# One graph layer on one core: the second half of the source spread behind the low sums, the node indicator scaled on ScalarE, the high mean products ahead of the low mean, and the gathered rows added right behind the reciprocal

## The chip, the cores and the metric

The kernel runs on one core of a Trainium2 chip. The metric is the device time of one execution in microseconds (us). Engines are called by their usual names, with the profile's short ones beside them: TensorE (PE, its weight loads PEld), VectorE (DVE), ScalarE (ACT), GpSimd (POOL) and SyncE (SP), which issues transfers.

## The reference, cut to what matters

The layer works on N = 50,000 nodes with D = 256 features and E = 75,000 edges (src, dst), of which 50,000 are self loops.

```
h    = concat(x[src], x[dst])
msgs = silu(h @ W1.T + b1) @ W2.T + b2
agg  = segment_sum(msgs, src) ; cnt = segment_sum(1, src) ; agg = agg / (cnt + 1e-8)
gi = agg @ w_ih.T + b_ih ;  gh = x @ w_hh.T + b_hh
r = sigmoid(i_r + h_r) ; z = sigmoid(i_z + h_z) ; n = tanh(i_n + r * h_n)
x_new = (1 - z) * n + z * x
out = layernorm(x + (gamma * (x_new - mu) / sqrt(var + 1e-5) + beta))
```

## The kernel before

The program has two stages. The first computes for all nodes the two halves of h @ W1.T: xa_rows (the source half, kept as a high and a low part, so that two fp32r products together have more precision than one) and xb_rows (the destination half plus b1), and sorts the edges into a table of at most two rounds per tile. W2 is folded into w_ih, as wc. The second stage is what this change touches. It walks over NT = 391 tiles of 128 nodes.

For one tile c, the second stage does this. GpSimd gathers the destination rows of its edges (got). TensorE spreads the tile's source rows (part) over its edges with one-hot matrices (sel_t) into the PSUM bank b_pre. VectorE adds both (L1111, pre). ScalarE takes silu twice, once rounded (msg_h) and once full (msg), and GpSimd subtracts them (L1285, msg_l). TensorE sums the messages of each node into bank b_sum: `sum_high` (L970), which carries two extra columns of ones and so counts the edges, and `sum_low` (L975). VectorE reads the count: an indicator min(count, 1) goes to the tile mean (L1165), count + 1e-8 to inv (L1166), and its reciprocal follows (L1170). ScalarE scales the sum by it (L1070, `scale_sum`). TensorE transposes the mean (L983, `transpose_mean`), ScalarE copies it rounded (L1018, mh), and VectorE takes the rest (L1097, ml). TensorE then adds the products of the mean to the gates (`input_gates`: a bias product L989, four high and two low products, and the same again for the candidate). The products of x itself are `hidden_gates` and `hidden_candidate`. ScalarE takes tanh of the gates (L1041, trz), VectorE makes the candidate's input (L1127, L1134), ScalarE the candidate (L1065), GpSimd subtracts it from x (L1279, diff), and VectorE goes on: L1140 and L1146 (new state xn), its statistics, L1181 (gamma), L1188 (`add_beta`, xbeta = x + beta) and L1196 (`residual`, o_sb). ScalarE writes the normed result (L1077).

The order on each engine is written out by hand. `run(engine, stages, lo, hi)` walks over steps c and calls, in the order of the list, each stage for tile c + offset. Six steps stand in a hardware loop (XS = 6), so each engine takes a branch once in six tiles. Between engines there are only semaphores. An engine takes its instructions in order, and a `wait_ge` stops it and all behind it. On GpSimd every third tile has an extra copy (L1264, fetch_slot). b_sum and the transposed mean share one bank, so `sum_high` of the next tile waits for ml.

Of the kernel before, what the change touches and what calls it, by code (L numbers as in the profile page):

```python
# [29 lines left out]
ALU = mybir.AluOpType  # L30
ACT = mybir.ActivationFunctionType
AX = mybir.AxisListType

P = 128
# [24 lines left out]
XS = 6  # L59
# [8 lines left out]
def build(nc, x, src, dst, W1, b1, W2, b2, w_ih, w_hh, b_ih, b_hh, gamma, beta, out):  # L68
    ctx = ExitStack()
    with ctx:  # L70
# [582 lines left out]
        with ExitStack() as tmp:  # L653
# [219 lines left out]
            with nc.Block() as block:  # L873
# [36 lines left out]
                def _(pe):  # L910
# [13 lines left out]
                    def split_product(bank, high, low, weight, a, z, first, last, put=False):  # L924


                        n = 0
                        for left, right in ((high, weight[0]), (high, weight[1]), (low, weight[0])):
                            for k in range(KC):
                                mm = nc.tensor.matmul(bank, left(k), right[:, k, a:z], start=first and n == 0, stop=last and n == 5,  # L930
                                                      skip_group_check=put)
                                n += 1
                        return mm
# [18 lines left out]
                    def spread_sources(u, c):  # L952

                        pe.wait_ge(a_loaded[c % AS], 16 * (XS // AS) * u + 16 * (c // AS + 1))
                        pe.wait_ge(S["selt_copied"], XS * u + (c + 1))
                        if c >= 1:
                            pe.wait_ge(S["pre_ready"], XS * u + c)
                        for r in range(FAST):
                            nc.tensor.matmul(b_pre[:, r * D:(r + 1) * D], sel_t[:, c % 3, r * P:(r + 1) * P], part[:, c % AS, 0, :], start=True, stop=False)  # L959
                            last = nc.tensor.matmul(b_pre[:, r * D:(r + 1) * D], sel_t[:, c % 3, r * P:(r + 1) * P], part[:, c % AS, 1, :], start=False, stop=True)  # L960
                        last.then_inc(S["pre_done"], 1)
# [43 lines left out]
                    with pe.If(rounds["PE"] <= FAST):  # L1005
                        run(pe, ((-1, transpose_mean), (0, hidden_gates), (-1, input_gates), (0, sum_high), (1, spread_sources), (0, sum_low),
                                 (0, hidden_candidate), (2, transposes)), -2, NT + 1)
                    with pe.Else():
                        in_turn(pe, (transposes, spread_sources, hidden_gates, sum_high, sum_low, further,
                                     transpose_mean, hidden_candidate, input_gates), further)  # L1010

                @block.scalar
                def _(act):
# [53 lines left out]
                    def scale_sum(u, c):  # L1067

                        act.wait_ge(S["inv_done"], 2 * XS * u + (2 * c + 2))
                        nc.scalar.activation(mean[:, c % 2, 0:D], b_sum[:, 0:D], ACT.Copy, scale=inv[:, 1, c % 2:c % 2 + 1]).then_inc(S["mean_ready"], 1)  # L1070
# [23 lines left out]
                def _(dve):  # L1094
# [148 lines left out]
                    with dve.If(rounds["DVE"] <= FAST):  # L1243
                        run(dve, ((0, add_destinations), (-1, mean_low), (-5, shift_row), (-4, residual_stats), (-4, residual_stats_there),
# [3 lines left out]
                                  (-1, add_beta), (-3, residual)), -2, NT + 5)  # L1248
# [126 lines left out]
```

## Time and profile before

| | before |
|---|---|
| median of 3 runs | 3469.62 us (3468.83 to 3478.26) |
| the profiled execution's own time | 3457.55 us |
| its span, first to last instruction | 3455.9 us |
| PE busy, share of the span | 3379.8 us, 98% |
| DVE busy | 3175.2 us, 92% |
| ACT busy | 2407.3 us, 70% |
| POOL busy | 2619.2 us, 76% |

Busy time is the time in which the profile shows an instruction on the engine. Instructions overlap at their ends: the next one often starts before the one before it has left the engine. So what an instruction takes of its engine's time is the distance from its start to the next start where nothing waits, which is less than its duration. The first stage lasts to about 900 us, the second from there to the end.

### The profile page before, as it was taken

The page shows a single profiled execution, that of the slowest core. Times are in us where ns is not written, and L with a number is a line of the kernel's source. Part 1 is how long each engine was busy: PE and PEld are TensorE (multiplying, and loading weights), DVE is VectorE, ACT ScalarE, POOL GpSimd, SP SyncE. Part 2 cuts the span into 40 slices and gives each one's busy share as a digit, 9 for nine tenths or more (in the row PEclk, how much of TensorE's full clock was granted, in tenths as well). Part 3 has the DMA queues.
Part 4 walks back from the last instruction along what each step waited for, and adds up shares of the span by engine and source line. Part 5 has one row for each costly group of instructions (what it writes and reads, how often), then busy time and mean ns, then how long its engine had stood idle before and what let it go on. Part 6 is the DMA issues. An engine that isn't in the chain of part 4 may idle for free.

```text
span 3455.9 us, 90607 instructions
## 1 busy us (share of the span) xinstructions
PE 3379.8 (98%) x22746; PEld 2976.2 (86%) x22747; DVE 3175.2 (92%) x10589; ACT 2407.3 (70%) x5982; POOL 2619.2 (76%) x3189
## 2 busy tenths in 40 slices
PE   6999999999899999999999999999999999999998
PEld 5888888888688888888888888888888888888887
DVE  5888888888599999999999999999999999999998
ACT  4666666666477777777777777777777777777776
POOL 3666666666588878888888788887888888888886
PEclk9999999999999999999999999999999999999999
DMA  5666666666444443434344444443444444444442
GB/s 173 235 241 240 237 233 238 240 239 234 162 121 123 123 123 120 126 120 126 120 126 120 125 120 125 120 125 121 123 123 121 125 122 124 122 124 122 124 121 86
DMA packets 271311, 517.70 MB, mean 150 GB/s; under 512 B 55334, under 2 KB 157766, under 8 KB 258856
## 3 DMA queue, kind: packets, MB, share of 16 engines
q1 hardware_dynamic: 214984, 414.38, 37.0%
q0 software_dynamic: 56288, 102.89, 10.0%
q8 instruction: 14, 0.23, 0.0%
q14 instruction: 25, 0.20, 0.0%
HBM read 311.44 MB, written 205.62 MB: 150 GB/s over the span
## 4 chain that ended last, share of the span: by engine, by line
PE 71%; issue 1%; DVE 1%; POOL 1%; ACT 0%; DMA 0%; SPq 0%; POOLq 0%; DVEq 0%; ACTq 0%
PE bank L930 47%; PE bank L983 6%; PE bank L975 3%; PE bank L970 3%; PE bank L960 3%; PE bank L959 3%; PE bank L989 3%; PE bank L919 2%; PE bank L991 1%; PE bank L921 1%; POOL sb_got L1272 0%; POOL sb_msg_l L1285 0%; DMA sb_part<-xa_rows 0%; POOL sb_rstd L1305 0%; DVE sb_o_sb L1196 0%
## 5 line engine op out<-in xcount | busy, mean ns | idle before, releaser
L1272 POOL DMA_INDIRECT sb_got<-xb_rows,sb_slot x782 | 794.4, 1016 | 195.8 <-issue 192.9
L630 POOL DMA_INDIRECT edge_table<-sb_pay,sb_index x586 | 575.3, 982 | 196.2 <-issue 189.2
L930 PE MATMUL bank<-sb_whh,sb_xh 128*128 128x512 f32 (+1 forms) x3128 | 711.5, 349 | 0.0
L930 PE MATMUL bank<-sb_wc,sb_mh 128*128 128x512 f32 (+1 forms) x3128 | 679.1, 339 | 0.0
L930 PEld LDWEIGHTS bank<-sb_wc,sb_mh 128*128 128x128 f32 x3128 | 507.3, 188 | 75.1
L1285 POOL TENSOR_TENSOR sb_msg_l<-sb_msg,sb_msg_h 128x512 fp32r<-128x512 f32 x391 | 536.1, 1371 | 37.4 <-ACT sb_msg L1034 25.6
L930 PEld LDWEIGHTS bank<-sb_whh,sb_xh 128*128 128x128 f32 x3128 | 478.5, 189 | 35.8
L1065 ACT ACTIVATE sb_cand<-sb_cand_in 128x256 f32<-128x256 f32 x391 | 164.3, 420 | 378.8 <-DVE sb_cand_in L1134 378.8
L930 PE MATMUL bank<-sb_whh,sb_xl 128*128 128x512 f32 (+1 forms) x1564 | 403.3, 339 | 0.0
L930 PE MATMUL bank<-sb_wc,sb_ml 128*128 128x512 f32 (+1 forms) x1564 | 401.7, 338 | 0.0
L1279 POOL TENSOR_TENSOR sb_diff<-sb_xs,sb_cand 128x256 f32<-128x256 f32 x391 | 284.7, 728 | 131.0 <-ACT sb_cand L1065 131.0
L1018 ACT ACTIVATE sb_mh<-bank 128x384 fp32r<-128x384 f32 x391 | 192.5, 492 | 258.6 <-PE bank L983 258.6
L1196 DVE SCALAR_TENSOR_TENSOR sb_o_sb<-sb_g_sb,sb_rstd,sb_xbeta 128x256 f32<-128x256 f32 x391 | 329.2, 842 | 0.0
L1305 POOL TENSOR_TENSOR sb_rstd<-sb_arg,sb_columns 128x2 f32<-128x2 f32 (+1 forms) x393 | 284.6, 724 | 30.7
L548 DVE CUSTOM_DVE_ANT_0 sb_scratch<-bank,sb_onehot 128x392 f16<-128x392 f32 x586 | 304.3, 555 | 0.0
L930 PEld LDWEIGHTS bank<-sb_wc,sb_ml 128*128 128x128 f32 x1564 | 267.3, 188 | 35.8
L930 PEld LDWEIGHTS bank<-sb_whh,sb_xl 128*128 128x128 f32 x1564 | 268.5, 189 | 34.0
L494 ACT ACTIVATE sb_rows<-bank 128x256 f32<-128x256 f32 x391 | 150.5, 385 | 211.4 <-PE bank L408 211.4
L408 PE MATMUL bank<-sb_w1b,sb_xt_high 128*128 128x256 f32 x1564 | 297.2, 312 | 0.0
L561 DVE TENSOR_TENSOR sb_parts<-bank,sb_parts 128x256 fp32r<-128x256 f32 x391 | 165.8, 424 | 114.2 <-ACT sb_parts L501 105.4
L1111 DVE TENSOR_TENSOR sb_pre<-bank,sb_got 128x512 f32<-128x512 f32 x391 | 264.8, 677 | 2.9 <-PE bank L960 2.9
L1031 ACT ACTIVATE sb_msg_h<-sb_pre 128x512 fp32r<-128x512 f32 x391 | 252.6, 646 | 0.1
(149 smaller groups left out, 9338.8 us busy)
## 6 DMA issues: line engine op xcount, KB each, us to landing
sb_part<-xa_rows SPq DMA_DIRECT2D x390, 256.0 KB, 3.1
xa_rows<-sb_parts SPq DMA_DIRECT2D x97, 1024.0 KB
sb_xs<-in_x_dram SPq DMA_DIRECT2D x390, 128.0 KB, 2.0
out_dram<-sb_out_sb SPq DMA_DIRECT2D x390, 128.0 KB, 2.3
sb_x<-in_x_dram SPq DMA_DIRECT2D x97, 512.0 KB
xb_rows<-sb_rows SPq DMA_DIRECT2D x97, 512.0 KB, 2.7
sb_got<-xb_rows,sb_slot POOLq DMA_INDIRECT x782, 3.6
edge_table<-sb_pay,sb_index POOLq DMA_INDIRECT x586
```

The source lines that it names most:

```text
L408: last = nc.tensor.matmul(row_bank[q % 2][:, 0:D], xt[:, q % 2, d, :], w[:, d, :], start=False, stop=(n == 5), skip_group_check=True)
L548: nc.vector.tensor_tensor_reduce(out=scratch[:, half, :], in0=rank_bank[half][:, 0:NW], in1=onehot[:, q, half, :], scale=1.0, scalar=0.0, ...
L630: pool.indirect_dma_start(table, bass.IndirectOffsetOnAxis(ap=index[:, c % 2, n:n + 1], axis=0), pay[:, c % 2, n:n + 1], None, bounds_chec ...
L930: mm = nc.tensor.matmul(bank, left(k), right[:, k, a:z], start=first and n == 0, stop=last and n == 5, skip_group_check=put)
L983: last = nc.tensor.transpose(b_mean[:, k * P:(k + 1) * P], mean[:, c % 2, k * P:(k + 1) * P], ident[:, :])
L1031: nc.scalar.activation(msg_h[:, c % 2, :, 0:D], rows_of_pre, ACT.Silu).then_inc(S["silu_h_done"], 1)
L1111: nc.vector.tensor_tensor(pre[:, c % 2, :], b_pre[:, :], got[:, c % 3, :], ALU.add).then_inc(S["pre_ready"], 1)
L1196: nc.vector.scalar_tensor_tensor(out=o_sb[:, c % 3, :], in0=g_sb[:, c % 2, :], scalar=rstd[:, c % 3, 0:1], in1=xbeta[:, c % 3, :], op0=ALU ...
L1272: pool.indirect_dma_start(got[:, c % 3, r * D:(r + 1) * D], None, xb_rows, bass.IndirectOffsetOnAxis(ap=slot[:, (c // GROUP) % 2, r, c % G ...
L1279: nc.gpsimd.tensor_tensor(diff[:, c % 2, :], xs[:, c % XS, :], cand[:, c % 2, :], ALU.subtract).then_inc(S["diff_done"], 1)
L1285: nc.gpsimd.tensor_tensor(msg_l[:, c % 2, :, :], msg[:, :, :], msg_h[:, c % 2, :, 0:D].bitcast(F32), ALU.subtract).then_inc(S["msg_l_done" ...
L1305: nc.gpsimd.tensor_tensor(rstd[:, c % 3, k], arg[:, c % 3, k], columns[:, 0:2][:, k], ALU.pow).then_inc(S["rstd_done"], 1)
```

## The change

On TensorE, `spread_sources` (four products) becomes `spread_first` and `spread_second` (two products each), and the second stands behind `sum_low`. `input_gates` waits for mh at its start, and for ml only ahead of the two low products of the gates. On ScalarE, `scale_sum` copies 258 columns in place of 256, so the indicator (count times 1 / (count + 1e-8)) comes from it, and it takes over the wait for mt_done. On VectorE the instruction that made the indicator is gone, and `add_destinations` stands behind `inverse`, for the next tile, ahead of `add_beta` and `residual`.

```diff
-    def split_product(bank, high, low, weight, a, z, first, last, put=False):
+    def split_product(bank, high, low, weight, a, z, first, last, put=False, low_there=None):
         n = 0
         for left, right in ((high, weight[0]), (high, weight[1]), (low, weight[0])):
+            if left is low and low_there:
+                pe.wait_ge(*low_there)
...
-    def spread_sources(u, c):
+    def spread_first(u, c):
         pe.wait_ge(a_loaded[c % AS], 16 * (XS // AS) * u + 16 * (c // AS + 1))
         pe.wait_ge(S["selt_copied"], XS * u + (c + 1))
         if c >= 1:
             pe.wait_ge(S["pre_ready"], XS * u + c)
-        for r in range(FAST):
...
+        spread(c, 0)
+
+    def spread_second(u, c):
+        spread(c, 1).then_inc(S["pre_done"], 1)
...
     def input_gates(u, c):
-        pe.wait_ge(S["ml_done"], XS * u + (c + 1))
+        pe.wait_ge(S["mh_done"], XS * u + (c + 1))
...
-        split_product(b_rz[c % 2][:, :], *mean_parts(c), wc, 0, 2 * D, False, True).then_inc(S["rz_done"], 1)
+        split_product(b_rz[c % 2][:, :], *mean_parts(c), wc, 0, 2 * D, False, True,
+                      low_there=(S["ml_done"], XS * u + (c + 1))).then_inc(S["rz_done"], 1)
...
-    (0, sum_high), (1, spread_sources), (0, sum_low), (0, hidden_candidate), (2, transposes)
+    (0, sum_high), (1, spread_first), (0, sum_low), (1, spread_second), (0, hidden_candidate), (2, transposes)
...
     def scale_sum(u, c):
         act.wait_ge(S["inv_done"], 2 * XS * u + (2 * c + 2))
-        nc.scalar.activation(mean[:, c % 2, 0:D], b_sum[:, 0:D], ACT.Copy, scale=inv[...]).then_inc(S["mean_ready"], 1)
+        if c >= 2:
+            act.wait_ge(S["mt_done"], XS * u + (c - 1))
+        nc.scalar.activation(mean[:, c % 2, 0:D + 2], b_sum[:, 0:D + 2], ACT.Copy, scale=inv[...]).then_inc(S["mean_ready"], 1)
...
     def number(u, c):
         dve.wait_ge(S["sum_done"], XS * u + (c + 1))
-        if c >= 2:
-            dve.wait_ge(S["mt_done"], XS * u + (c - 1))
-        nc.vector.tensor_scalar(mean[:, c % 2, 2 * P:2 * P + 2], b_sum[:, D:D + 2], 1.0, None, ALU.min)
...
-    run(dve, ((0, add_destinations), (-1, mean_low), ...
-              (0, number), (0, inverse), (-1, add_beta), (-3, residual)), -2, NT + 5)
+    run(dve, ((-1, mean_low), ...
+              (0, number), (0, inverse), (1, add_destinations), (-1, add_beta), (-3, residual)), -2, NT + 5)
```

On TensorE, between the transposed mean of one tile and that of the next, the rows from `sum_high` on stood like this (L970 is sum_high, L959 and L960 the spread, L975 sum_low, L930 hidden_candidate):

```order
L970 MATMUL bank<-sb_msg_h,sb_sel 128x258 x2
L959 MATMUL bank<-sb_part,sb_sel_t 128x256
L960 MATMUL bank<-sb_part,sb_sel_t 128x256
L959 MATMUL bank<-sb_part,sb_sel_t 128x256
L960 MATMUL bank<-sb_part,sb_sel_t 128x256
L975 MATMUL bank<-sb_msg_l,sb_sel 128x256 x2
L930 MATMUL bank<-sb_whh,sb_xh 128x256 x4
L930 MATMUL bank<-sb_whh,sb_xl 128x256 x2
```

In the changed kernel, at the same place (L976 is sum_high, L966 and L967 the spread, L981 sum_low, L932 hidden_candidate):

```order
L976 MATMUL bank<-sb_msg_h,sb_sel 128x258 x2
L966 MATMUL bank<-sb_part,sb_sel_t 128x256
L967 MATMUL bank<-sb_part,sb_sel_t 128x256
L981 MATMUL bank<-sb_msg_l,sb_sel 128x256 x2
L966 MATMUL bank<-sb_part,sb_sel_t 128x256
L967 MATMUL bank<-sb_part,sb_sel_t 128x256
L932 MATMUL bank<-sb_whh,sb_xh 128x256 x4
L932 MATMUL bank<-sb_whh,sb_xl 128x256 x2
```

The two low sums have moved ahead of two of the four spread products; all else stands as before.

On VectorE, from the candidate's input of a tile to the low mean, the rows before were these (L1134 candidate_input, L1165 the indicator, L1166 and L1170 the reciprocal, L1188 add_beta, L1196 residual, L1111 add_destinations, L1097 mean_low):

```order
L1134 SCALAR_TENSOR_TENSOR sb_cand_in<-sb_u_sb,bank 128x256
L1165 TENSOR_SCALAR sb_mean<-bank 128x2
L1166 TENSOR_SCALAR sb_inv<-bank 128x1
L1170 RECIPROCAL sb_inv<-sb_inv 128x1
L1188 TENSOR_TENSOR sb_xbeta<-sb_xs,bank 128x256
L1196 SCALAR_TENSOR_TENSOR sb_o_sb<-sb_g_sb,sb_rstd,sb_xbeta 128x256
L1111 TENSOR_TENSOR sb_pre<-bank,sb_got 128x512
L1097 TENSOR_TENSOR sb_ml<-bank,sb_mh 128x256
```

In the changed kernel they are these (L1143, L1172, L1176, L1120, L1194, L1202 and L1106 in the same roles, without the indicator):

```order
L1143 SCALAR_TENSOR_TENSOR sb_cand_in<-sb_u_sb,bank 128x256
L1172 TENSOR_SCALAR sb_inv<-bank 128x1
L1176 RECIPROCAL sb_inv<-sb_inv 128x1
L1120 TENSOR_TENSOR sb_pre<-bank,sb_got 128x512
L1194 TENSOR_TENSOR sb_xbeta<-sb_xs,bank 128x256
L1202 SCALAR_TENSOR_TENSOR sb_o_sb<-sb_g_sb,sb_rstd,sb_xbeta 128x256
L1106 TENSOR_TENSOR sb_ml<-bank,sb_mh 128x256
```

The indicator is gone, and the sum of the gathered rows stands two places earlier, ahead of xbeta and o_sb.

## Rows read from the trace of the kernel before

**Rows 1.** The page, busy us by engine over the span.

```profile
PE 3379.8 (98%) x22746; PEld 2976.2 (86%) x22747; DVE 3175.2 (92%) x10589; ACT 2407.3 (70%) x5982; POOL 2619.2 (76%) x3189
```

**Rows 2.** Busy us by stretch: PE, PEld, DVE, ACT, POOL; clock, DMA share, GB/s.

```profile
960.00:3400.00 2440.00, 2433.96 (x15612) 2138.97 (x15611) 2352.07 (x7612) 1814.18 (x4185) 1966.79 (x2412) 1.00 0.41 123
```

**Rows 3.** Groups by line, 1000 to 3400 us: count, busy us, mean ns, idle before.

```profile
L1196 DVE SCALAR_TENSOR_TENSOR sb_o_sb<-sb_g_sb,sb_rstd,sb_xbeta 128x256 f32<-128x256 f32 x375 | 317.0, 845 | 0.0
...
L1285 POOL TENSOR_TENSOR sb_msg_l<-sb_msg,sb_msg_h 128x512 fp32r<-128x512 f32 x374 | 513.7, 1373 | 25.4 <-ACT sb_msg L1034 14.1
```

**Rows 4.** Timeline of PE: start us, duration us, line, count in the row.

```profile
2008.56 0.55 PE L983 MATMUL bank<-sb_ident,sb_mean 128*128 128x128 f32 x3
...
2013.30 0.28 PE L959 MATMUL bank<-sb_part,sb_sel_t 128*128 128x256 f32 x1
2013.41 0.28 PE L960 MATMUL bank<-sb_part,sb_sel_t 128*128 128x256 f32 x1
2013.53 0.40 PE L975 MATMUL bank<-sb_msg_l,sb_sel 128*128 128x256 f32 x2
...
2014.49 0.38 PE L919 MATMUL bank<-sb_ident,sb_xs 128*128 128x128 f32 x2
2014.70 0.28 PE L921 MATMUL bank<-sb_ident,sb_sel 128*128 128x128 f16 x2
2014.96 0.55 PE L983 MATMUL bank<-sb_ident,sb_mean 128*128 128x128 f32 x3
```

**Rows 5.** Timeline of ACT over the same tile.

```profile
2009.15 0.49 ACT L1018 ACTIVATE sb_mh<-bank 128x384 fp32r<-128x384 f32 x1 [0.64 <-PE bank L983]
...
2011.60 0.42 ACT L1053 ACTIVATE sb_sel<-sb_sel 128x256 fp32r<-128x256 f16 x1
2011.90 0.61 ACT L1047 ACTIVATE bank<-sb_n_wide 128x512 f32<-128x512 f32 x1
2012.43 0.60 ACT L1041 ACTIVATE sb_trz<-bank 128x512 f32<-128x512 f32 x1
2013.99 0.42 ACT L1065 ACTIVATE sb_cand<-sb_cand_in 128x256 f32<-128x256 f32 x1 [0.96 <-DVE sb_cand_in L1134]
2014.43 0.48 ACT L1070 ACTIVATE sb_mean<-bank,sb_inv 128x256 f32<-128x256 f32 x1
```

**Rows 6.** Timeline of DVE over the same tile.

```profile
2013.08 0.42 DVE L1127 SCALAR_TENSOR_TENSOR sb_u_sb<-sb_trz,bank 128x256 f32<-128x256 f32 x1
2013.54 0.42 DVE L1134 SCALAR_TENSOR_TENSOR sb_cand_in<-sb_u_sb,bank 128x256 f32<-128x256 f32 x1
2013.97 0.16 DVE L1165 TENSOR_SCALAR sb_mean<-bank 128x2 f32<-128x2 f32 x1
2014.05 0.15 DVE L1166 TENSOR_SCALAR sb_inv<-bank 128x1 f32<-128x1 f32 x1
2014.23 0.17 DVE L1170 RECIPROCAL sb_inv<-sb_inv 128x1 f32<-128x1 f32 x1
2014.31 0.42 DVE L1188 TENSOR_TENSOR sb_xbeta<-sb_xs,bank 128x256 f32<-128x256 f32 x1
2014.65 0.85 DVE L1196 SCALAR_TENSOR_TENSOR sb_o_sb<-sb_g_sb,sb_rstd,sb_xbeta 128x256 f32<-128x256 f32 x1
2015.42 0.68 DVE L1111 TENSOR_TENSOR sb_pre<-bank,sb_got 128x512 f32<-128x512 f32 x1
2016.07 0.42 DVE L1097 TENSOR_TENSOR sb_ml<-bank,sb_mh 128x256 fp32r<-128x256 f32 x1
```

**Rows 7.** Timeline of POOL and, at 2004.94, of DVE beside it.

```profile
2004.93 1.48 POOL L1285 TENSOR_TENSOR sb_msg_l<-sb_msg,sb_msg_h 128x512 fp32r<-128x512 f32 x1
...
2004.94 0.42 DVE L1146 SCALAR_TENSOR_TENSOR sb_xn<-sb_zd,sb_cand 128x256 f32<-128x256 f32 x1
...
2011.85 1.21 POOL L1285 TENSOR_TENSOR sb_msg_l<-sb_msg,sb_msg_h 128x512 fp32r<-128x512 f32 x1
...
2014.49 0.73 POOL L1279 TENSOR_TENSOR sb_diff<-sb_xs,sb_cand 128x256 f32<-128x256 f32 x1 [0.34 <-ACT sb_cand L1065]
```

More of the change, by code:

```diff
@@ L957, in spread_sources, with spread @@
                             pe.wait_ge(S["pre_ready"], XS * u + c)
-                        for r in range(FAST):
-                            nc.tensor.matmul(b_pre[:, r * D:(r + 1) * D], sel_t[:, c % 3, r * P:(r + 1) * P], part[:, c % AS, 0, :], start=True, stop=False)
-                            last = nc.tensor.matmul(b_pre[:, r * D:(r + 1) * D], sel_t[:, c % 3, r * P:(r + 1) * P], part[:, c % AS, 1, :], start=False, stop=True)
-                        last.then_inc(S["pre_done"], 1)
+                        spread(c, 0)
+                    def spread_second(u, c):
+                        spread(c, 1).then_inc(S["pre_done"], 1)
+                    def spread(c, r):
+                        nc.tensor.matmul(b_pre[:, r * D:(r + 1) * D], sel_t[:, c % 3, r * P:(r + 1) * P], part[:, c % AS, 0, :], start=True, stop=False)
+                        return nc.tensor.matmul(b_pre[:, r * D:(r + 1) * D], sel_t[:, c % 3, r * P:(r + 1) * P], part[:, c % AS, 1, :], start=False, stop=True)
                     def sum_high(u, c):
@@ L1005, in _ @@
                     with pe.If(rounds["PE"] <= FAST):
-                        run(pe, ((-1, transpose_mean), (0, hidden_gates), (-1, input_gates), (0, sum_high), (1, spread_sources), (0, sum_low),
+                        run(pe, ((-1, transpose_mean), (0, hidden_gates), (-1, input_gates), (0, sum_high), (1, spread_first), (0, sum_low), (1, spread_second),
                                  (0, hidden_candidate), (2, transposes)), -2, NT + 1)
                     with pe.Else():
-                        in_turn(pe, (transposes, spread_sources, hidden_gates, sum_high, sum_low, further,
+                        in_turn(pe, (transposes, spread_first, spread_second, hidden_gates, sum_high, sum_low, further,
                                      transpose_mean, hidden_candidate, input_gates), further)
@@ L1069, in scale_sum @@
                         act.wait_ge(S["inv_done"], 2 * XS * u + (2 * c + 2))
-                        nc.scalar.activation(mean[:, c % 2, 0:D], b_sum[:, 0:D], ACT.Copy, scale=inv[:, 1, c % 2:c % 2 + 1]).then_inc(S["mean_ready"], 1)
+                        if c >= 2:
+                            act.wait_ge(S["mt_done"], XS * u + (c - 1))
+                        nc.scalar.activation(mean[:, c % 2, 0:D + 2], b_sum[:, 0:D + 2], ACT.Copy, scale=inv[:, 1, c % 2:c % 2 + 1]).then_inc(S["mean_ready"], 1)
                     def second_norm(u, c):
@@ L1243, in _ @@
                     with dve.If(rounds["DVE"] <= FAST):
-                        run(dve, ((0, add_destinations), (-1, mean_low), (-5, shift_row), (-4, residual_stats), (-4, residual_stats_there),
+                        run(dve, ((-1, mean_low), (-5, shift_row), (-4, residual_stats), (-4, residual_stats_there),
                                   (-2, gated_difference), (-4, residual_moments), (2, select), (-2, new_state), (1, x_low),
@@ L1247, in _ @@
                                   (-1, reset_gate), (-1, candidate_input), (0, number), (0, inverse),
-                                  (-1, add_beta), (-3, residual)), -2, NT + 5)
+                                  (1, add_destinations), (-1, add_beta), (-3, residual)), -2, NT + 5)
                     with dve.Else():
```

## The prediction, on record before the result was known

> **What bounds the kernel now.** I read the page first, then the busy times by stretch, the groups by line, and last the timelines of the four engines over one tile. The page shows PE at 98% and DVE at 92% [rows 1], and between 960 and 3400 us PE shows 2434 of 2440 us at full clock [rows 2]. Read so, PE would have nothing to give. But a PE row's end is modelled, so a short wait hides under it, and I look at starts instead. The second stage passes one tile in about 2400 / 374 = 6.42 us, by the count of L1285 over 2400 us [rows 3]; the tile in the timelines takes 14.96 - 8.56 = 6.40 [rows 4].
>
> In that tile PE starts its two small transposes L921 at 2014.70 and the transposes of the mean L983 at 2014.96. Two L921 should take little: the two L919 ahead, which are twice as wide in bytes, take 14.70 - 14.49 = 0.21 together, so two L921 are done after 0.1 to 0.2 and L983 could start from about 14.81 to 14.91 [rows 4]. The first of them also has no work to overlap its weight load with, which costs some hundredths more. I put PE's wait at 0.2 us in a tile (bounds 0.05, the shorter gap alone, and 0.26, all of 14.70 to 14.96): PE unhindered would turn in about 6.2 us, not 6.4.
>
> What it waits for is a ring that I can follow link by link. PE L983 at 8.56; ACT copies mh at 9.15 and then works without a gap until trz, which starts at 12.43 and ends at 13.03 [rows 5]; DVE starts u at 13.08, cand_in at 13.54 (it needs u whole), the indicator at 13.97, inv at 14.05, the reciprocal at 14.23, ending 14.40 [rows 6]; ACT scales the mean at 14.43, ending 14.91 [rows 5]; PE transposes at 14.96 [rows 4]. Each link starts within 0.03 to 0.06 of the one before it. The ring is 6.40 us, the whole tile. PE's load, DVE's load and POOL's load are each shorter. So what counts is only what lies on this ring.
>
> **The change, part by part.**
>
> *Spread split.* Two spread products go behind sum_low. They take 13.53 - 13.30 = 0.23 [rows 4], so sum_low ends 0.23 earlier. That matters because the indicator at 13.97 starts just after sum_low's end, 13.53 + 0.40 = 13.93. VectorE itself would have been ready sooner: a 256-wide instruction gives way to the next after 0.34 (14.31 to 14.65), so at 13.54 + 0.34 = 13.88 [rows 6]. This part brings 0.09. The add of the gathered rows now needs the second spread, which ends where sum_low's second product ended, 13.93; it is wanted at 14.14 or later (below), so nothing is lost.
>
> *The indicator goes.* It takes 14.05 - 13.97 = 0.08 of the ring [rows 6]. With both: inv at 13.88, reciprocal 0.18 later at 14.06, ending 14.23, and 0.03 on, 14.26, the scaling could start, 0.17 earlier than now. But ACT is still in the candidate, which cannot move: it starts at 13.99 behind cand_in. The nearest rows for how soon ACT passes on are L1053, with the same 0.42 duration, and L1047 behind it: 11.90 - 11.60 = 0.30 [rows 5]. So the scaling starts at 14.29, and the gain is 14.43 - 14.29 = 0.14, not 0.17. Bounds: 0.17, if ACT passes on as fast as the reciprocal arrives, and 0.01, if the candidate has to end first (14.41 in place of 14.43). I take 0.12, near the row of the same duration and a little under it, as the tiles at the loop's turn carry an extra that this does not touch. Two more columns are two of 258 and cost nothing that the rows can tell. The wait for mt_done that moves to ScalarE is for a transpose two tiles ago. It is passed while the candidate runs; if it were taken after the wait for inv it would cost some hundredths, which the margin below holds. Behind it stand the copy mh and all of ScalarE's tile.
>
> *High products ahead of ml.* Before, the first product of the mean waited for ml. ml starts as mh ends (16.07, where mh, one tile after 9.15, ends at 15.55 + 0.49) and takes 0.42 [rows 5, 6], so it is whole some 1.5 us after L983's start. PE has the rest of its transposes and six 512-wide hidden products to do first, which take about as long. What is won lies between 0 and 0.1 us of PE's time in a tile, and PE's time is not the ring: I count zero. The cover is PE's slack of 0.2; if that is used up, it is worth up to 39 us.
>
> *The add of the gathered rows moves.* It leaves the total of DVE unchanged but for the residual. The residual takes 0.85 in this tile and 845 ns on average [rows 3, 6], twice an instruction of its width. It starts at 14.65 inside POOL's diff, 14.49 to 15.22 [rows 7], and ends at 15.50, 0.28 after diff ends. I read that as: it does not move until diff is over. Behind the add (0.60 by the starts 15.42 and 16.07 less its wait) it starts at 14.06 + 0.08 + 0.60 + 0.34 = 15.08, with 0.1 more if the three waits of the add, which had a long instruction to hide under, are now seen. Diff then ends at the old time, so the residual ends near 15.5 as before, but the 0.63 us add is no longer behind it: mean_low could start near 15.4 and finds mh at 15.54 + 0.49 less the gain, near 15.9. VectorE gains half a microsecond of room in each tile. It lies ahead of mean_low, where ACT sets the time. So nothing on the ring; what it does buy is safety for the links behind ml. The gathered rows and the part rows are loaded more than a tile ahead, and remain so.
> The Trainium skill, page "SBUF — State Buffer", section "Who interferes with whom", says that a Vector instruction with two SBUF inputs and a GpSimd one that reads SBUF exclude each other, and that the first to start keeps the ports for its whole length. This case's residual agrees (0.28 us after diff's end). By that rule the add, with one input in PSUM, is free to run beside diff, and the sum stays as it is.
>
> *Sum.* 0.12 us on a ring that is run 388 times (391 tiles less the filling) is 47 us. Against it stands one cost. In every third tile POOL ends msg_l late, at 11.85 + 1.21 = 13.06 [rows 7], 0.47 ahead of sum_low's start at 13.53; sum_low's weights are loaded some 0.11 earlier (one product, 13.41 to 13.53), at 13.42. That load now moves to 13.19, and POOL, which hangs on the candidate, moves nearer by 0.12: a margin near zero, with a wait of up to 0.1 in a third of the tiles. PE still has some 0.08 of slack then. I charge 3 us. So -44 us: the profiled execution goes from 3457.55 to about 3414, and the median, which stood 12 us above the profiled one, from 3469.6 to 3425.
>
> **The rivals.**
>
> *PE or the inverse sets the end, more is gained.* If ACT takes the mean as soon as inv is there, the gain is 0.17 x 388 = 66 us, 3404. Past 0.20 in a tile PE's own work bounds, 78 us, 3392: nothing can be better. For it: ScalarE does pass on before its durations end (L1047 to L1041 0.53 for 0.61). Against: the row with the same duration gives 0.30. Chance 0.2.
>
> *The gain is taken by a new wait.* ACT takes the mean after the candidate is whole (gain 0.01), or msg_l holds sum_low in most tiles and PE comes late to L983. For it: the margin of near zero just worked out. Against: only each third tile is late, and PE has slack. 0.03 to 0.06 of gain is left, 3446 to 3458; in the extreme 3466. Chance 0.15.
>
> *Slower: msg_l blocks the new state.* POOL's msg_l starts at 2004.93 and DVE's xn, with two SBUF inputs, at 2004.94. xn takes its usual 0.42, and msg_l takes 1.48, not the 1.21 of the tile where it starts later [rows 7]. So xn wins this tie, and msg_l is stretched. By the mean of 1.373 this happens in (1.373 - 1.21) / 0.27 = 0.6 of the tiles [rows 3, 7]. Were msg_l to win, xn would wait some 1.2 us; DVE has 0.15 or less to spare ahead of u, so a tile would cost 1.05. The change decides it if it moves msg_l ahead of xn by a few hundredths more. For 0.6 x 388 = 233 tiles that is +245, 3670; some 45 flipped tiles eat up all the gain, and 55 make it slower by more than 10 us. For it: the margin is a hundredth. Against: both hang on mh (msg_l by ScalarE's unbroken row, xn by ml), which the change leaves alone, and POOL itself comes later against mh, not earlier. Chance 0.1.
> The rule of that page would have given msg_l the ports already now, since it started first; here the row goes the other way, and the row decides. By the rule the change adds nothing either, as the order of the two starts stays.
>
> **How the numbers follow.** Forecast 3425, chance 0.55, its own range 3412 to 3438; more gained 3392 to 3410, 0.2; gain mostly taken 3440 to 3466, 0.15; slower 0.1. The range 3396 to 3454 leaves out the slower case and the ends of the others, about 0.2. What this kernel's runs can tell from no change is 0.3%, some 10 us: faster is 0.55 + 0.2 + 0.09 = 0.84, same 0.06, slower 0.10.
>
> **What would show it.** Right: L983 starts nearer behind L921 but still late by some hundredths; the mean's scaling starts 0.30 behind the candidate's start; inv starts 0.34 behind cand_in; the mean's transposes follow each other in about 6.28; the residual's mean falls from 845 ns toward 450 to 600, and idle time appears on DVE ahead of mean_low; msg_l's mean stays near 1.37 us and xn's at 0.42. Wrong: the scaling 0.42 behind the candidate; a PE wait ahead of the low sums in all tiles; xn with durations over 1 us; a wait of DVE's add for the second spread.

## The result and the profile after

The changed kernel took 3456.92 us (median of 5 runs, 3446.71 to 3458.78) against 3469.7 us before (5 runs, 3468.83 to 3478.26). The ratio is 0.9945, with a 95% interval of 0.9924 to 0.9967. It is faster by 13 us where 45 were forecast, and it lies 3 us above the top of the range, 3454.

The page by engine, over a span of 3455.6 us, answers to [rows 1]:

```profile
PE 3354.5 (97%) x22746; PEld 2985.8 (86%) x22747; DVE 3040.9 (88%) x10198; ACT 2368.5 (69%) x5982; POOL 2579.8 (75%) x3189
```

PE is no busier, DVE has lost 134 us of busy time, and the span is that of the kernel before. (The profiled execution, 3457.28 us, is by chance as long as the one profiled before, 3457.55 us, whose median lies 12 us higher.)

Was the ring wrong? The timelines of one tile answer to [rows 4 to 6]. Columns: start us, duration us, engine, line, operation, and the wait ahead of it in brackets. First PE:

```profile
2011.56 0.27 PE L921 MATMUL bank<-sb_ident,sb_sel 128*128 128x128 f16 x2
2011.70 0.55 PE L989 MATMUL bank<-sb_ident,sb_mean 128*128 128x128 f32 x3
```

then ACT:

```profile
2010.86 0.42 ACT L1072 ACTIVATE sb_cand<-sb_cand_in 128x256 f32<-128x256 f32 x1 [0.97 <-DVE sb_cand_in L1143]
2011.19 0.46 ACT L1079 ACTIVATE sb_mean<-bank,sb_inv 128x258 f32<-128x258 f32 x1
2012.28 0.49 ACT L1025 ACTIVATE sb_mh<-bank 128x384 fp32r<-128x384 f32 x1 [0.64 <-PE bank L989]
```

and DVE:

```profile
2010.41 0.42 DVE L1143 SCALAR_TENSOR_TENSOR sb_cand_in<-sb_u_sb,bank 128x256 f32<-128x256 f32 x1
2010.75 0.15 DVE L1172 TENSOR_SCALAR sb_inv<-bank 128x1 f32<-128x1 f32 x1
2010.93 0.16 DVE L1176 RECIPROCAL sb_inv<-sb_inv 128x1 f32<-128x1 f32 x1
2011.10 0.69 DVE L1120 TENSOR_TENSOR sb_pre<-bank,sb_got 128x512 f32<-128x512 f32 x1
...
2012.04 0.48 DVE L1202 SCALAR_TENSOR_TENSOR sb_o_sb<-sb_g_sb,sb_rstd,sb_xbeta 128x256 f32<-128x256 f32 x1
2012.81 0.42 DVE L1106 TENSOR_TENSOR sb_ml<-bank,sb_mh 128x256 fp32r<-128x256 f32 x1 [0.29 <-ACT sb_mh L1025]
```

The ring has done what it was asked. inv starts 0.34 behind the candidate's input, the scaling 0.33 behind the candidate (0.44 before), and the transposes of the mean 0.14 behind L921's start, not 0.26. VectorE waits for mh, with time to spare. In the same trace, mean transposes follow each other in 6.27 us in four of the six places of the loop (6.39 before). I measure this from the start of L989's first weight load to the next, over 360 tiles.

But the mean over the 360 tiles is 6.408 us, against 6.409 before. Thirty-one of them last 7.49 us. One begins with the very transposes at 2011.70. Here is what VectorE does in it:

```profile
2013.72 0.47 DVE L1149 SCALAR_TENSOR_TENSOR sb_zd<-sb_trz,sb_diff 128x256 f32<-128x256 f32 x1
2014.11 0.17 DVE L1214 BATCH_NORM_AGGREGATE sb_mv<-sb_stats 128x2 f32<-128x6 f32 x1
2014.20 1.76 DVE L1128 TENSOR_SCALAR sb_sel<-sb_lane,sb_slot 128x128 f16<-128x128 f16 x2
2014.50 1.69 DVE L1155 SCALAR_TENSOR_TENSOR sb_xn<-sb_zd,sb_cand 128x256 f32<-128x256 f32 x1
2016.12 0.41 DVE L1112 TENSOR_TENSOR sb_xl<-bank,sb_xh 128x256 fp32r<-128x256 f32 x1
```

and GpSimd, which answers to [rows 7]:

```profile
2011.36 0.73 POOL L1285 TENSOR_TENSOR sb_diff<-sb_xs,sb_cand 128x256 f32<-128x256 f32 x1 [0.35 <-ACT sb_cand L1072]
2012.04 0.19 POOL L1270 COPY sb_slot<-sb_slots 128x12 int32 x1
2012.40 1.02 POOL L1278 DMA_INDIRECT sb_got<-xb_rows,sb_slot  x1 [0.18 <-issue]
2013.73 0.96 POOL L1278 DMA_INDIRECT sb_got<-xb_rows,sb_slot  x1 [0.31 <-issue]
2014.70 1.20 POOL L1291 TENSOR_TENSOR sb_msg_l<-sb_msg,sb_msg_h 128x512 fp32r<-128x512 f32 x1
```

The two selects, which take 0.38 to 0.51 together in the other tiles, take 1.76: the second ends at 15.96, just after msg_l at 15.90. The new state xn, usually 0.42, takes 1.69 behind it. VectorE stood still while msg_l ran. ScalarE, whose next step needs the selects, names it in the table of waits (engine, line, what it waited for: us in total, times, longest):

```profile
ACT sb_sel L1060 <- DVE sb_sel L1128: 36.8, 32, 1.2
PEld bank L989 <- ACT sb_mean L1079: 33.1, 32, 1.0
```

31 tiles by 7.49 - 6.27 = 1.22 us are 38 us. The forecast of 3425 plus 38 is 3463; without these tiles the profiled execution would have taken about 3419. All 31 stand in one of the six places of the loop, a tile with GpSimd's copy of the slots (I call these copy tiles); of the 60 tiles in that place, 29 have no such wait. The runs of the changed kernel spread over 12 us (3446.71 to 3458.78); whether the number of long tiles differs from run to run, no trace shows.

Why now? In a copy tile of the kernel before, msg_l started 11.85 - 8.56 = 3.29 us after the mean's transposes [rows 4, 7]. Here it is 14.70 - 11.70 = 3.00. GpSimd has moved up, since the copy takes 0.19. Before, it took 390 ns in each of 125 tiles, as this group by line of the kernel before shows (count, busy us, mean ns):

```profile
L1264 POOL COPY sb_slot<-sb_slots 128x12 int32 x125 | 48.8, 390 | 0.0
```

It had started while the residual, itself held by diff, was still running. In that same tile of the kernel before:

```profile
2008.26 0.86 DVE L1196 SCALAR_TENSOR_TENSOR sb_o_sb<-sb_g_sb,sb_rstd,sb_xbeta 128x256 f32<-128x256 f32 x1
2008.78 0.39 POOL L1264 COPY sb_slot<-sb_slots 128x12 int32 x1
```

In the changed kernel the residual starts as diff ends, at 2012.04, and the copy beside it gets through first. The second gather then starts at 13.73, with zd's start at 13.72; zd takes 0.47, not 0.42, the selects come 0.05 late, and the second one runs into the end of the gather's issue (14.69) and msg_l (14.70) behind it.

This holds in one of the two places of the loop that have a copy. In the other the residual starts first, and the copy still waits for its end:

```profile
2032.19 0.48 DVE L1202 SCALAR_TENSOR_TENSOR sb_o_sb<-sb_g_sb,sb_rstd,sb_xbeta 128x256 f32<-128x256 f32 x1
2032.27 0.46 POOL L1270 COPY sb_slot<-sb_slots 128x12 int32 x1
```

There msg_l starts 3.37 us after the mean's transposes (3.38 before), and no tile is long in this way. In three of the four places without a copy msg_l has moved back, to 2.93 to 2.95 from 2.76; in the fourth it stands at 2.91 as before.

### The profile page after: what moved, and what is told of

The parts are those of the page before. It is cut to its first block, busy times and chain, and to the rows that moved or that the text cites. A ratio compares the mean times of both kernels' runs of the same rounds, so it can differ in the third digit from the quotient of the medians.

```text
span 3455.6 us, 90153 instructions
## 1 busy us (share of the span) xinstructions
PE 3354.5 (97%) x22746; PEld 2985.8 (86%) x22747; DVE 3040.9 (88%) x10198; ACT 2368.5 (69%) x5982; POOL 2579.8 (75%) x3189
## 4 chain that ended last, share of the span: by engine, by line
PE 64%; DVE 4%; issue 2%; ACT 1%; POOL 1%; DMA 0%; SPq 0%; ACTq 0%; DVEq 0%; POOLq 0%
PE bank L932 43%; PE bank L989 5%; PE bank L981 2%; PE bank L967 2%; PE bank L966 2%; PE bank L976 2%; PE bank L995 2%; PE bank L919 2%; DVE sb_sel L1128 2%; PE bank L998 1%; PE bank L921 1%; ACT sb_mh L1025 1%; DVE sb_stats L1160 0%; ACT sb_mean L1079 0%; DVE sb_cand_in L1143 0%
## 5 line engine op out<-in xcount | busy, mean ns | idle before, releaser
L932 PE MATMUL bank<-sb_whh,sb_xh 128*128 128x512 f32 (+1 forms) x3128 | 711.6, 350 | 0.0
L932 PE MATMUL bank<-sb_wc,sb_mh 128*128 128x512 f32 (+1 forms) x3128 | 682.1, 340 | 0.0
L932 PEld LDWEIGHTS bank<-sb_wc,sb_mh 128*128 128x128 f32 x3128 | 507.4, 188 | 88.8
L1291 POOL TENSOR_TENSOR sb_msg_l<-sb_msg,sb_msg_h 128x512 fp32r<-128x512 f32 x391 | 510.0, 1304 | 25.8 <-ACT sb_msg L1041 12.9
L932 PEld LDWEIGHTS bank<-sb_whh,sb_xh 128*128 128x128 f32 x3128 | 479.4, 189 | 41.3 <-issue 5.1
L932 PE MATMUL bank<-sb_wc,sb_ml 128*128 128x512 f32 (+1 forms) x1564 | 401.8, 338 | 0.0
L932 PE MATMUL bank<-sb_whh,sb_xl 128*128 128x512 f32 (+1 forms) x1564 | 400.6, 337 | 0.0
L932 PEld LDWEIGHTS bank<-sb_wc,sb_ml 128*128 128x128 f32 x1564 | 266.9, 188 | 36.5
L932 PEld LDWEIGHTS bank<-sb_whh,sb_xl 128*128 128x128 f32 x1564 | 266.6, 188 | 33.5
L1106 DVE TENSOR_TENSOR sb_ml<-bank,sb_mh 128x256 fp32r<-128x256 f32 x391 | 166.2, 425 | 141.1 <-ACT sb_mh L1025 141.1
L1120 DVE TENSOR_TENSOR sb_pre<-bank,sb_got 128x512 f32<-128x512 f32 x391 | 270.4, 692 | 4.7 <-PE bank L967 3.3
```

Source lines behind the costliest of these rows:

```text
L1120: nc.vector.tensor_tensor(pre[:, c % 2, :], b_pre[:, :], got[:, c % 3, :], ALU.add).then_inc(S["pre_ready"], 1)
L1291: nc.gpsimd.tensor_tensor(msg_l[:, c % 2, :, :], msg[:, :, :], msg_h[:, c % 2, :, 0:D].bitcast(F32), ALU.subtract).then_inc(S["msg_l_done" ...
```

## The experiments

Times are medians; a ratio is to the kernel before as measured beside it, with its 95% interval. The kernel before moved between these comparisons: 3463.3 in the first group of four, 3470.3 in the second group (add back, indicator, no split), 3480.9 in the last two. These ran on different chips (14 for the first group, 7 for the second, then 5 and 6), so times are best compared within a group.

### What shuts VectorE out: the selects with fp32 input

```diff
-  nc.vector.tensor_scalar(sel16[:, c % 3, r, :], lane16[:, :], ...
+  nc.vector.tensor_scalar(sel16[:, c % 3, r, :], lane[:, :], ...
```

> The changed kernel with the two selects reading the lane numbers as fp32 in place of fp16 (same values, same output type). In the changed kernel 31 tiles between 1080 and 3400 us last 7.49 us, not 6.28: in them the second select lasts 1.62 us and the new state xn 1.69 us, both until msg_l on GpSimd ends. Theory A: the select is the one that is shut out, by the fast mode in which it runs with fp16 on both sides, and xn only queues behind it. Then with fp32 input no tile is long, a select takes longer (0.3 us and more), and the time falls by about 31 x 1.2 = 37 us to 3412 to 3425. Theory B: xn is shut out, as it has two inputs in SBUF. Then the long tiles stay, near 30, and the time stays at 3445 to 3460.

Measured: 3758.41 us, ratio 1.0847 (1.0809 to 1.0886). Both theories miss by 300 us. The groups by line (count, busy us, mean ns), 1000 to 3400 us:

```profile
L1155 DVE SCALAR_TENSOR_TENSOR sb_xn<-sb_zd,sb_cand 128x256 f32<-128x256 f32 x335 | 458.3, 1368 | 0.0
L1128 DVE TENSOR_SCALAR sb_sel<-sb_lane,sb_slot 128x128 f16<-128x128 f32 x668 | 167.8, 301 | 0.0
```

Of 360 tiles, xn lasts over 0.9 us in 286, and the select in 3 of them. One such tile, VectorE first:

```profile
1998.11 0.56 DVE L1128 TENSOR_SCALAR sb_sel<-sb_lane,sb_slot 128x128 f16<-128x128 f32 x2
1998.59 1.47 DVE L1155 SCALAR_TENSOR_TENSOR sb_xn<-sb_zd,sb_cand 128x256 f32<-128x256 f32 x1
```

and GpSimd:

```profile
1998.58 1.20 POOL L1291 TENSOR_TENSOR sb_msg_l<-sb_msg,sb_msg_h 128x512 fp32r<-128x512 f32 x1
```

So both are open to it. The select is long in 3 tiles, where the fp16 one was in 31, which is half of what theory A said. That the fast mode is the reason is not shown: the edit also moves the rows (two fp32 selects start 0.17 us apart, two fp16 ones 0.14), and the fp32 select still meets the gather. In 25 tiles the first of the pair lasts 0.49 to 0.50 us in place of 0.25 and ends 0.05 behind the end of the second gather's issue.

The slower selects bring xn 0.07 us later, and then xn itself, with its two inputs in SBUF, loses to msg_l. In the tile shown msg_l starts 0.01 ahead of it. In most, 175 of the long ones, xn's row starts 0.08 to 0.16 ahead of msg_l's, while the second gather is still being issued; 34 tiles with such a lead get through. This is the rival "msg_l blocks the new state", at 286 of 360 tiles: 3758 lies 339 us above the 3419 of the kernel with early selects, 1.2 us for each long tile, where the rival's price was 1.05. The Trainium skill, page "SBUF — State Buffer", section "Who interferes with whom", names both kinds as contenders, tensor_scalar in a fast mode and two inputs in SBUF. The rows agree with that. They agree less with its rule that the first to start wins. In the changed kernel the second select starts 0.36 to 0.39 before msg_l and loses, and in the kernel before xn starts up to 0.014 after msg_l and wins in all of 177 tiles. By these rows the start that the profile shows is not the moment at which it is settled who goes first.

### When it happens: the copy ahead of diff

```diff
-  (-2, roots), (-4, last_roots), (-1, differ), (4, fetch_slot)), -4, NT + 5)
+  (-2, roots), (-4, last_roots), (4, fetch_slot), (-1, differ)), -4, NT + 5)
```

> The changed kernel with GpSimd's copy of the slots (every third tile) ahead of diff, in time in which GpSimd waited 0.35 us, not behind it. All long tiles were tiles with that copy, where it held up the two gathers by 0.09 us, so that the second gather's issue ended 2.99 us after the transposes of the mean began and not 2.90. Theory A (the race hangs on where the second gather ends): no long tile, 3412 to 3425. Theory B (the race hangs on something else in the step, such as the turn of the loop): long tiles stay in the same place, 3445 to 3460.

Measured: 3491.59 us, ratio 1.0073 (1.0056 to 1.0090), worse, against both theories:

```profile
ACT sb_sel L1060 <- DVE sb_sel L1128: 72.8, 63, 1.2
```

It doubled the waits, and it tells more than the success would have. In the changed kernel the two places of the loop with a copy differed: in one the second gather started 2.03 us after the mean's transposes and 31 of 60 tiles were long, in the other 2.40 and none were. With the copy early, the second of these places has its gather at 2.04, and 51 of its 60 tiles are long; the first has it at 2.02, and 11 of 60 are. In three of the places without a copy, at 1.94 to 1.96, none of 180 is, and none in the fourth. So a tile can become long where the second gather starts at 2.02 to 2.04, just at or behind the start of zd (2.02): no tile of these two kernels with a start outside that strip is. Within it the recorded starts do not tell which way a tile goes. Of the 41 tiles of the changed kernel with a start at 2.026 to 2.033, 31 are long, and what tips the others is open. 62 long tiles at 1.22 us over 3419 make 3495, and 3492 was measured.

### The cure: the selects 0.4 us earlier

```diff
-  (-4, residual_stats), (-4, residual_stats_there), (-2, gated_difference), (-4, residual_moments), (2, select), (-2, new_state)
+  (-4, residual_stats), (2, select), (-4, residual_stats_there), (-2, gated_difference), (-4, residual_moments), (-2, new_state)
```

> The changed kernel with the selects 0.4 us earlier on VectorE, between the statistics of the residual and the wait for them, ahead of the gated difference. Theory A (select meets the end of the second gather's issue and the start of msg_l): it now runs in the gap between the two gathers, no long tile, 3410 to 3425. Theory B (xn is what is shut out): xn still starts near msg_l, about 0.1 us earlier than before, so long tiles become fewer or stay, 3425 to 3460.

Measured: 3418.79 us (3417.93 to 3420.47), ratio 0.9870 (0.9854 to 0.9887). The groups by line:

```profile
L1155 DVE SCALAR_TENSOR_TENSOR sb_xn<-sb_zd,sb_cand 128x256 f32<-128x256 f32 x380 | 162.4, 427 | 0.0
L1128 DVE TENSOR_SCALAR sb_sel<-sb_lane,sb_slot 128x128 f16<-128x128 f16 x756 | 155.7, 248 | 0.0
```

No select and no xn is long. In its timeline the selects run between the statistics and zd:

```profile
2005.66 0.40 DVE L1128 TENSOR_SCALAR sb_sel<-sb_lane,sb_slot 128x128 f16<-128x128 f16 x2
2005.97 0.42 DVE L1149 SCALAR_TENSOR_TENSOR sb_zd<-sb_trz,sb_diff 128x256 f32<-128x256 f32 x1
2006.31 0.17 DVE L1214 BATCH_NORM_AGGREGATE sb_mv<-sb_stats 128x2 f32<-128x6 f32 x1
2006.43 0.42 DVE L1155 SCALAR_TENSOR_TENSOR sb_xn<-sb_zd,sb_cand 128x256 f32<-128x256 f32 x1
```

and msg_l starts at 2006.58, 0.15 behind xn. In all 360 tiles xn leads by at least 0.07. The mean period is 6.310 us; 6.300 without three tiles of over 7.2 us that the kernel before has as well, in the same places of the loop. This is the time that the forecast's ring gives, 3425, with 6 us to spare. It is reached only with the long waits gone.

### The add of the gathered rows, alone and undone

Its move alone, on the kernel before:

> The kernel before with only the add of the gathered rows moved behind the reciprocal. The ring (ScalarE's mean, the transposes, mh to trz, u, the candidate's input, the reciprocal) is untouched: without long tiles 3467 to 3472. The residual falls from 845 to 480 ns, since it no longer starts inside diff. If freeing the residual is also what moves the gathers against the selects, long tiles appear here as well, 1.2 us each: up to 3510 with 31 of them.

```diff
-  run(dve, ((0, add_destinations), (-1, mean_low), ...
+  run(dve, ((-1, mean_low), ...
-            (0, number), (0, inverse), (-1, add_beta), (-3, residual)), -2, NT + 5)
+            (0, number), (0, inverse), (1, add_destinations), (-1, add_beta), (-3, residual)), -2, NT + 5)
```

Measured: 3492.69 us, ratio 1.0086 (1.0069 to 1.0103). Its groups and its waits:

```profile
L1196 DVE SCALAR_TENSOR_TENSOR sb_o_sb<-sb_g_sb,sb_rstd,sb_xbeta 128x256 f32<-128x256 f32 x370 | 176.8, 478 | 0.0
L1264 POOL COPY sb_slot<-sb_slots 128x12 int32 x123 | 23.5, 191 | 0.0
...
ACT sb_sel L1053 <- DVE sb_sel L1119: 30.6, 26, 1.2
```

The residual falls to 478 ns and the copy to 191, and 26 tiles are long; the others take 6.405 us, as before. 26 by 1.15 is 30 us, and 29 were lost. The move alone makes long tiles, again in one of the two copy places.

Undone in the changed kernel:

```diff
-  run(dve, ((-1, mean_low), ...          (0, inverse), (1, add_destinations), (-1, add_beta) ...
+  run(dve, ((0, add_destinations), (-1, mean_low), ...          (0, inverse), (-1, add_beta) ...
```

> The changed kernel with the add of the gathered rows back at its old place; all other parts stay. If the add's move causes the long tiles (it lets the residual run after diff, so that the copy of the slots takes 0.19 and not 0.39 us and the gathers start earlier), there are none here and the period is the 6.29 us of the ring: 3412 to 3425. The residual is near 850 ns again. If the shorter ring alone causes them, they stay: 3445 to 3460.

Measured: 3437.36 us, ratio 0.9911 (0.9895 to 0.9928), between the two. The waits of ScalarE on the select are gone, the residual is at 997 ns and the copy at 389, but nine tiles have a long xn (2.03 us in most, msg_l starting 0.55 behind it), and the rest averages 6.315 us, against 6.294 in the changed kernel. So the shorter ring makes a few long tiles of its own.

Undone in the kernel with early selects, where nothing is long:

```diff
-  (the same two lines, in the kernel with early selects)
+  run(dve, ((0, add_destinations), (-1, mean_low), ...          (0, inverse), (-1, add_beta) ...
```

> The kernel with the early selects (no long tile, 3419 us) and the add of the gathered rows back at its old place. The ring as the prediction had it is untouched by that: 3419 if it is the whole bound. But the residual then starts inside diff and lasts until diff ends, and the add stands behind it, so VectorE may reach the low mean later than mh: with the add at its old place the residual took 998 ns on average and the tiles without a long wait 6.315 us, 0.02 more than in the changed kernel. Then 3424 to 3432.

Measured: 3444.44 us, ratio 0.9899 (0.9878 to 0.9920), against 3418.25 for the next kernel, measured beside it, which differs from the one with early selects by nothing that costs (next section). The move is thus worth 26 us in this kernel, and I had counted it at nothing. It is no fixed price: in the changed kernel, by the 6.315 and 6.294 above, it is worth 0.02 us in a tile without a long wait, 8 us in all, and here 0.06. The residual and two waits:

```profile
L1202 DVE SCALAR_TENSOR_TENSOR sb_o_sb<-sb_g_sb,sb_rstd,sb_xbeta 128x256 f32<-128x256 f32 x377 | 366.4, 972 | 0.0
...
DVE sb_u_sb L1136 <- ACT sb_trz L1048: 28.1, 163, 0.4
PEld bank L981 <- POOL sb_msg_l L1291: 17.3, 64, 1.3
```

The loss lies in three of the six places of the loop (6.46, 6.39 and 6.38 us; the other three are as without the edit). In the first of them PE waits for msg_l, so that part of the loss is GpSimd's and not the ring's: this wait comes to 17.3 us in all, and to 4.9 in the kernel with early selects. How the two others lose their 0.1 us I have not traced.

### The high products ahead of ml

In the kernel with early selects, undone:

```diff
-  pe.wait_ge(S["mh_done"], XS * u + (c + 1))
+  pe.wait_ge(S["ml_done"], XS * u + (c + 1))
-  split_product(..., False, True, low_there=(S["ml_done"], XS * u + (c + 1)))
+  split_product(..., False, True)
```

> The kernel with the early selects, with the products of the mean waiting for ml at their start again, as before the change. By the ring, PE's time there is covered by its slack and nothing changes: 3417 to 3421. If that slack is used up now, up to 0.1 us in a tile, 3430 to 3458.

Measured: 3418.25 us, ratio 0.9821 (0.9801 to 0.9841); the kernel with early selects had taken 3418.79 in another group. The traces say the same: a tile takes 6.31 us in both. Nothing, as counted.

### The indicator alone, and no split of the spread

The indicator moved to ScalarE, on the kernel before:

```diff
-  nc.vector.tensor_scalar(mean[:, c % 2, 2 * P:2 * P + 2], b_sum[:, D:D + 2], 1.0, None, ALU.min)
-  nc.scalar.activation(mean[:, c % 2, 0:D], b_sum[:, 0:D], ...)
+  nc.scalar.activation(mean[:, c % 2, 0:D + 2], b_sum[:, 0:D + 2], ...)
```

> The kernel before with only the indicator moved to ScalarE's scaling of the sum. By the ring the reciprocal comes 0.08 us earlier and the scaling with it, as it stays behind the 0.30 us that the candidate needs: 0.08 x 388 = 31 us, 3436 to 3442. If the added wait on ScalarE costs some hundredths in the ring, 3445 to 3455.

Measured: 3457.51 us, ratio 0.9964 (0.9952 to 0.9977). Tiles without a long wait take 6.361 us, 0.040 less than before, where 0.08 was expected; ten have a long xn. Odd and even places of the loop differ (6.33 and 6.38 to 6.41), with the residual at 928 ns. The added wait on ScalarE is no candidate for the rest: in the changed kernel it is there as well and the scaling starts 0.33 behind the candidate. What takes the other 0.04 I have not traced.

The changed kernel with both pairs of spread products ahead of the low sums:

```diff
-  (1, spread_first), (0, sum_low), (1, spread_second),
+  (1, spread_first), (1, spread_second), (0, sum_low),
```

> The changed kernel with both pairs of spread products ahead of the low sums, as before. inv then waits for the low sums again, 0.09 us, but the scaling, held by the candidate for all but 0.03 us of it, starts only 0.05 to 0.06 us later: +20 us on the ring. The sums stand 0.23 us later. Against the changed kernel without long tiles (about 3420) 3440; with 30 long tiles 3476.

Measured: 3464.08 us, ratio 0.9986 (0.9973 to 0.9999), 20 long tiles in the profiled run, the others 6.342 us, 0.048 more than in the changed kernel. The expectation was 0.05 to 0.06.

### The early selects alone

On the kernel before, the same edit as in the cure:

```diff
-  (-4, residual_stats), (-4, residual_stats_there), ... (2, select), (-2, new_state)
+  (-4, residual_stats), (2, select), (-4, residual_stats_there), ... (-2, new_state)
```

> The kernel before with only the selects moved 0.4 us earlier. The kernel before had no long tiles and the selects are not on the ring: no change, 3460 to 3472. If early selects save something of their own (they fill the pause in which VectorE waits for its statistics), up to 0.03 us in a tile, 3455 to 3460, and the gain of the early selects in the changed kernel is then not all owed to the long tiles.

Measured: 3461.75 us (3459.71 to 3462.33), ratio 0.9944 (0.9924 to 0.9965), but beside a kernel before at 3480.91 (3473.99 to 3486.94). Its tiles take 6.406 us, those of the kernel before 6.401. By the traces the edit brings nothing on its own, by the ratio 0.6%. The kernels with early selects repeat from one comparison to the other (3418.79 and 3418.25), while the kernel before went from 3463 to 3481. One reading is that the kernel before loses some of its own close meetings of xn and msg_l in some runs, of which I have no trace; another is the chip, which changed from one group to the next. I leave it open. It also means that a ratio here can hold some tenths of a per cent that belong to the kernel before.

### The ring shortened further

TensorE does one of the six hidden products ahead of the mean's transposes, and ScalarE takes the gates' tanh ahead of n_put, on the kernel with early selects:

```diff
-  run(pe, ((-1, transpose_mean), (0, hidden_gates), (-1, input_gates), ...
+  run(pe, ((0, hidden_first), (-1, transpose_mean), (0, hidden_rest), (-1, input_gates), ...
-  (2, widen_sel), (0, put_n), (-1, gates), (-1, candidate)
+  (2, widen_sel), (-1, gates), (0, put_n), (-1, candidate)
```

> The kernel with the early selects, and the ring shortened at two more places: TensorE does one of the six hidden products ahead of the transposes of the mean, in time in which it waited for the scaled mean, and ScalarE takes the tanh of the gates ahead of the bias copy n_put, not behind it. If the ring is the bound, it falls by up to 0.2 us in a tile and TensorE's own work takes over, at 6.20 us in a tile and not 6.28: 3388 to 3400. If new meetings of GpSimd and VectorE arise from the shifted times, long tiles come back at 1.2 us each: 3400 to 3450.

Measured: 3421.32 us, ratio 0.9828 (0.9808 to 0.9849), no gain. Five places of the loop take 6.24 to 6.25 us, and one, a copy tile, 6.60, where PE waits for msg_l:

```profile
PEld bank L992 <- POOL sb_msg_l L1302: 24.1, 67, 1.4
PEld bank L1000 <- ACT sb_mean L1090: 0.3, 1, 0.3
```

PE no longer waits for the mean: 0.3 us in total, against 33.1 in the changed kernel, nearly all of it in long tiles, and 1.5 in the one with early selects. What took its place is the cost that the prediction charged 3 us for, at 24 us: the low sums came forward, and msg_l did not. So the last kernel puts the low sums back behind both pairs of spread products, for which the mean now has time, and the copy ahead of diff:

```diff
-  (1, spread_first), (0, sum_low), (1, spread_second),
+  (1, spread_first), (1, spread_second), (0, sum_low),
-  (-1, differ), (4, fetch_slot)), -4, NT + 5)
+  (4, fetch_slot), (-1, differ)), -4, NT + 5)
```

> The kernel with the ring shortened at two more places, and two edits for what held it: there five tiles in six took 6.24 to 6.25 us, but the one of six in which GpSimd's copy of the slots comes and the two after it in the queue are late took 6.60, as TensorE's low sums waited for msg_l. The low sums go behind both pairs of spread products again (0.24 us later; the scaled mean was ready 0.3 us before TensorE took it), and the copy goes ahead of diff. If msg_l alone holds that tile, all tiles take 6.25: 3395 to 3405. If the copy ahead of diff only moves the lateness, that tile keeps 0.1 to 0.2 us of it: 3405 to 3415. If new meetings of the selects or xn with msg_l arise: above 3420.

Measured: 3398.21 us (5 runs, 3396.94 to 3398.65), ratio 0.9765 (0.9748 to 0.9783), the fastest of all. Its PE timeline:

```profile
2002.87 0.48 PE L953 MATMUL bank<-sb_whh,sb_xh 128*128 128x512 f32 x1
2003.19 0.49 PE L1000 MATMUL bank<-sb_ident,sb_mean 128*128 128x128 f32 x3
...
2009.05 0.28 PE L921 MATMUL bank<-sb_ident,sb_sel 128*128 128x128 f16 x2
2009.14 0.48 PE L953 MATMUL bank<-sb_whh,sb_xh 128*128 128x512 f32 x1
2009.46 0.49 PE L1000 MATMUL bank<-sb_ident,sb_mean 128*128 128x128 f32 x3
```

The hidden product follows L921 without a gap. All six places take 6.24 to 6.26 us. The copy ahead of diff, in whose company the changed kernel had come out 73 us above the early selects, brings no long tile here, with the selects out of the way. The two edits of this last step were not run apart, so what each of them gives is not shown.

## Why the prediction was wrong

**What bounds the kernel**: right. PE's 98% held a wait of about 0.2 us, and the ring of ScalarE, VectorE and TensorE set the period. The kernels without long tiles bear it out, at 6.27 us in the undisturbed places where 6.28 was forecast, and 3418.8 us in all.

**The spread split**: right in direction and size, 0.048 us in a tile on top of the other parts, where the sum leaves it 0.04 to 0.06 (0.12, or 0.14, less the indicator's 0.08).

**The indicator**: on the ring, but worth 0.040 alone, not 0.08. The term took all of the instruction's time as the ring's. With the residual still held by diff (928 ns) VectorE's own chain may be too close behind; that was not tested.

**The ring's term in all**: 0.12 us forecast, 0.107 measured, 6.401 to 6.294 us over the tiles without a long wait. The sum took 0.30 us from the candidate's start to the scaling, from a row of the same duration. It is 0.33, 0.11 less than the 0.44 before.

**High products ahead of ml**: right, zero.

**The move of the add**: this is the step that failed. "So nothing on the ring; what it does buy is safety" is wrong on both sides. It is worth 0.02 us a tile in the changed kernel, and 26 us in the one with early selects. And it takes away what had kept GpSimd and VectorE apart. The prediction followed the residual out of diff and stopped there; the copy that the residual had held for 0.2 us in each third tile was one row further on. In one of the two places with a copy it now takes 0.19, the second gather and msg_l come forward, and the selects, which the prediction never listed among the instructions that can be shut out, meet them. That made 31 tiles 1.22 us longer, 38 us of a gain of 51. Which 31 of the 60 tiles in that place is luck as far as the rows show.

**The charge for msg_l against the low sums** (3 us): not seen in the changed kernel, in neither copy place. In one msg_l had moved up; in the other it stood where it had (3.37), the tiles take 6.27, and the margin held. Once the ring was shorter the cost was 24 us, eight times the charge.

**The slower rival**: its mechanism was close to the true one, VectorE shut out by msg_l, but through the selects and not through xn, which in the long tiles stands behind them. Its price for a flipped tile was 1.05 us and the measured one 1.22. The sign of being wrong that was named for it, xn over 1 us, came true in 31 tiles. Its argument against itself, "POOL itself comes later against mh, not earlier", holds in three of the four places without a copy (0.17 to 0.19 later) and fails in the copy place that counts: 0.29 us earlier, 3.00 for 3.29. It was given 0.1. It knew that 45 such tiles would eat up the gain, but gave no chance to fewer of them: with 31, most of the gain went and its sign stayed, an outcome for which the range had left no room above 3454.

## What to carry to other kernels

When an instruction is moved out from under another engine's hold, follow what was held behind it on that engine as well: the copy behind the residual, the gathers behind the copy. A pair that now runs side by side without loss may be doing so by a hundredth of a microsecond, and a row of starts in the trace, tile by tile, shows which pairs these are. Put what can be shut out, here the selects and xn, well clear of such a neighbour before tuning the ring around them. The kernel with room there also repeats better (3417.93 to 3420.47 us, against 3446.71 to 3458.78). And an average period can hide two kinds of tiles: the mean was 6.41 us before and after, with hardly a tile at 6.41 after.

## What the runs showed that I had not expected

- A VectorE instruction that has already started in the profile can still wait out a whole GpSimd instruction that starts 0.36 to 0.39 us later: the fp16 select, 1.62 us in place of 0.25, with a gather's issue ending in between. In the same place of the loop it got through in 29 of 60 tiles, and took 0.37.
- A VectorE instruction that starts after msg_l can win, by up to 0.014 us late in the kernel before, 0.023 in the changed one, and 0.09 with the fp32 selects, where others lost.
- Selects that read fp32 in place of fp16 bring the new state 0.07 us later in a tile, and the kernel comes out 339 us above the one without long tiles.
- The three or four tiles of over 7.2 us that nearly every kernel has, in the same places, were not looked into.
